# Attention outputs of batch 0 in four PSUM banks with its steps at other half steps, and the sums of x1 as 32-wide products

**Profile.** How to read it: one execution, slowest core, us unless ns; L and a number is a source line. 1 busy time by engine, 2 the same in 40 slices (tenths; PEclk the granted TensorE clock), 3 DMA queues, 4 the chain that set the end, 5 groups by cost and what they waited for, 6 DMA issues and landing times.

```text
span 2390.8 us, 33150 instructions
## 1 busy us (share of the span) xinstructions
PE 2341.3 (98%) x11488; PEld 1937.1 (81%) x11488; DVE 1647.4 (69%) x2754; ACT 1146.5 (48%) x1905; POOL 506.3 (21%) x528
## 2 busy tenths in 40 slices
PE   7879999999999999999999999999999999999998
PEld 6768888888888888888888888888888888888787
DVE  7867586685867758577585866858677585775643
ACT  5344454445454544454445454454545444554553
POOL 3331112122121222113121221221212221131200
PEclk9989999999999999999999999999999999999999
DMA  8153446354464544546445463444645445453342
GB/s 300 62 159 124 159 136 217 97 173 137 141 203 115 187 130 141 177 119 205 118 141 164 128 220 97 174 136 141 203 116 187 129 141 177 119 163 98 99 120 83
DMA packets 96983, 354.69 MB, mean 148 GB/s; under 512 B 11826, under 2 KB 11954, under 8 KB 86706
## 3 DMA queue, kind: packets, MB, share of 16 engines
q1 hardware_dynamic: 79922, 319.02, 38.2%
q0 software_dynamic: 16896, 33.56, 8.6%
HBM read 329.47 MB, written 23.07 MB: 147 GB/s over the span
## 4 chain that ended last, share of the span: by engine, by line
PE 92%; DVE 2%; issue 2%; ACT 1%; POOL 1%; POOLq 0%; DVEq 0%; ACTq 0%
PE acc L1186 28%; PE h_ps L1170 10%; PE h_ps L1172 9%; PE h_ps L1171 9%; PE m L1023 6%; PE m L1025 6%; PE m L1024 6%; PE m L1063 2%; PE m L1065 2%; PE m L1064 2%; PE m L1079 2%; PE m L1139 2%; PE m L1153 1%; PE m L1049 1%; PE m L1036 1%
## 5 line engine op out<-in xcount | busy, mean ns | idle before, releaser
L545 ACT ACTIVATE hid<-h_ps,b 128x512 f32<-128x512 f32 x253 | 174.4, 689 | 623.7 <-PE h_ps L1172 622.9
L1170 PE MATMUL h_ps<-x2T_hi,we_hi 128*128 128x512 f32 x1012 | 401.9, 397 | 1.3 <-DVE x2T_lo L874 1.3
L1186 PE MATMUL acc<-we_hi,h_hi 128*128 128x512 f32 x1008 | 400.9, 398 | 1.5 <-DVE h_lo L890 1.5
L890 DVE TENSOR_TENSOR h_lo<-hid,h_hi 128x512 fp32r<-128x512 f32 x252 | 224.0, 889 | 256.4 <-ACT h_hi L552 256.4
L1172 PE MATMUL h_ps<-x2T_hi,we_lo 128*128 128x512 f32 x1012 | 394.7, 390 | 0.0
L1171 PE MATMUL h_ps<-x2T_lo,we_hi 128*128 128x512 f32 x1012 | 393.9, 389 | 0.0
L1186 PE MATMUL acc<-we_hi,h_lo 128*128 128x512 f32 x1008 | 393.1, 390 | 0.0
L1186 PE MATMUL acc<-we_lo,h_hi 128*128 128x512 f32 x1008 | 392.8, 390 | 0.0
L880 DVE TENSOR_TENSOR we_lo<-raw,we_hi 128x1024 fp32r<-128x1024 f32 x256 | 318.6, 1245 | 35.8 <-ACT we_hi L535 35.7
L485 ACT ACTIVATE e_f<-m,sb_qkv,scale 128x512 f32<-128x512 f32 x120 | 93.5, 780 | 484.2 <-PE m L1025 483.2
L1023 PE MATMUL m<-xT_hi,wq 128*128 128x512 f32 x684 | 268.8, 393 | 8.8 <-DVE wq L659 8.5
(11 more groups left out here) (227 smaller groups left out, 3656.5 us busy)
## 6 DMA issues: line engine op xcount, KB each, us to landing
raw<-in_w SPq DMA_DIRECT2D x256, 512.0 KB, 4.1
wq<-wq_scratch SPq DMA_DIRECT2D x168, 512.0 KB, 3.4
x<-in_x_tok SPq DMA_DIRECT2D x16, 1024.0 KB, 5.5
x<-in_b_proj POOLq DMA_DIRECT2D x16, 1024.0 KB, 15.1
ctx_T<-in_ctxT SPq DMA_DIRECT2D x16, 1024.0 KB, 8.3
ctx_tok<-in_ctx_tok SPq DMA_DIRECT2D x16, 1024.0 KB, 4.8
x<-in_b POOLq DMA_DIRECT2D x16, 1024.0 KB, 11.6
out_dram<-x SPq DMA_DIRECT2D x15, 1024.0 KB, 4.8
```

The source lines that it names most:

```text
L545: act.activation(hid[:, f % 2, :], up_bank(b, f)[:, :], ACT.Relu, bias=b1[:, b % 2, f:f + 1]).then_inc(h_done, 1)
L890: dve.tensor_tensor(h_part(h_lo, xT_lo, b, f), hid[:, f % 2, :], h_part(h_hi, xT_hi, b, f).bitcast(F32), ALU.subtract).then_inc(hlo_done, 1)
L1170: pe.matmul(ps, we_hi[:, g % NW, js], x2T_hi[:, j, :], start=(j == 0), stop=False)
L1186: last = pe.matmul(acc[t][:, :], hx[:, f % 2, ts], wx[:, g % NW, C:], start=(f == 0 and n == 0), stop=(f == FC - 1 and n == 2))
```

**Timings so far.**

| what | value |
|---|---|
| time, median of 3 runs | 2390.39 us (2389.59 to 2393.25) |
| the profiled execution, its span | 2392.42 us, 2390.8 us |
| TensorE busy, share of the span | 2341.3 us, 98% |
| VectorE busy | 1647.4 us, 69% |
| ScalarE busy | 1146.5 us, 48% |
| GpSimd busy | 506.3 us, 21% |
| 60 to 110 us: TensorE busy, VectorE busy, granted clock | 46.05 us, 40.35 us, 0.97 |
| 110 to 130 us: the same | 9.73 us, 16.43 us, 0.66 |
| 130 to 150 us: the same | 15.26 us, 9.49 us, 0.66 |
| 300 to 400 us: the same | 99.94 us, 77.27 us, 1.00 |

**Computes.**

```python
x = layernorm(x + linear_attention(x))         # qkv, elu+1, cumulative sums over tokens, denominator, projection
x = layernorm(x + channel_attention(x, ctx))   # per head of 128 channels: x^T ctx over the 512 tokens, softmax, times ctx
x = layernorm(x + expert_ffn(x))               # one of 8 experts for a whole batch, chosen from mean(x) over tokens;
                                               # 512 -> 2048 -> 512 with relu
```

**Modification.** Three things change. The outputs of batch 0's channel attention go into four banks, one for each token tile, and the wait on the bank before falls away. Most steps of batch 0's channel attention are placed one to two half steps sooner, the first normalisation of batch 0 one later, and the split of batch 1's x into high and low parts two later (from half step 14 to 16). For all 16 batches the sums of x1 are made by 16 products with 32 columns of x_sum as weights, in place of four with 128.

```diff
--- before.py
+++ after.py
@@ -63,7 +63,7 @@
 
 
 JOB = [plan(*p) for p in ((0, 0, -12, -1), (1, 2, -9, 0), (2, 3, -3, 1), (4, 5, -1, 3), (5, 6, 1, 4), (6, 7, 2, 5), (10, 11, 4, 9), (11, 12, 6, 10), (12, 13, 7, 11), (14, 15, 8, 11), (15, 16, 10, 14), (16, 17, 12, 15))]
-SPLIT_1 = plan(-1, 14)
+SPLIT_1 = plan(-1, 16)
 LOAD_X = plan(17)
 LOAD_CTXT = plan(18)
 LOAD_XT = plan(20)
@@ -76,20 +76,20 @@
 PROJECT = plan(25, 23)
 CTX_SUM = plan(26, 24)
 SPLIT_X = plan(29, 27)
-NORM_1 = plan(31, 29)
+NORM_1 = plan(31, 30)
 GRAM = plan(33)
-SCORES = plan(34)
-CTX_ROW = plan(35)
-X_SUM = plan(36)
-EXPS = plan(39)
-WEIGH = plan(40, 40, 41)
-TURN = plan(43, 44, 44)
-CONST = plan(44, 46, 45)
-ATTEND = plan(45, 46, 46)
-NORM_2 = plan(51, 52, 52)
-MEAN = plan(54, 56, 55)
-ROUTE = plan(56, 57, 57)
-CHOOSE = plan(57, 58, 56)
+SCORES = plan(34, 32)
+CTX_ROW = plan(35, 33)
+X_SUM = plan(36, 34)
+EXPS = plan(39, 37)
+WEIGH = plan(40, 38, 41)
+TURN = plan(43, 42, 44)
+CONST = plan(44, 44, 45)
+ATTEND = plan(45, 44, 46)
+NORM_2 = plan(51, 50, 52)
+MEAN = plan(54, 54, 55)
+ROUTE = plan(56, 55, 57)
+CHOOSE = plan(57, 56, 56)
 FFN = plan(64, 62)
 
 
@@ -219,7 +219,7 @@
             return (acc if a == 1 else AB)[j % 2]
 
         def out_bank(c, t):
-            return acc[2 + t % 2] if c == 0 else M2
+            return (acc[2], acc[3], H_PS, M2)[t] if c == 0 else M2
 
         def numer(a):
             return X[NX - 1] if a == 1 else y
@@ -1091,7 +1091,9 @@
 
                 pe.wait_ge(cb_done, c + 1)
                 for h in range(XH):
-                    last = pe.matmul(col_ps[:, h, :], x_sum[:, h * P:h * P + P], ones[:, 0:SUM], start=True, stop=True)
+                    for k in range(0, P, SEG):
+                        last = pe.matmul(col_ps[k:k + SEG, h, :], x_sum[:, h * P + k:h * P + k + SEG], ones[:, 0:SUM],
+                                         start=True, stop=True)
                 last.then_inc(sx_mm, 1)
 
             def means(e):
@@ -1132,8 +1134,6 @@
                     pe.wait_ge(kb_done, c + 1)
                 elif c > 0:
                     pe.wait_ge(res2_done, TT * c + t)
-                elif t > 1:
-                    pe.wait_ge(res2_done, t - 1)
                 ps = out_bank(c, t)
                 for h in range(XH):
                     last = pe.matmul(ps[:, h * P:h * P + P], ctx_T[:, h, t * P:t * P + P], aT[:, h, :], start=True, stop=True)
```

**Forecast.** It took TensorE as full from the first feed-forward block on, with gains only in its earlier waits and the sums of x1. 0.2 - 0.7 + 1.9 + 0.9 + 3.0 gave about 5 us gained, 2385.5 us, range 2378 to 2392.

**Outcome.** The kernel needs nearly the same time, 0.31% less.

The changed kernel takes 2383.89 us (2382.71 to 2385.39, 8 runs); the kernel before took 2391.03 us (2389.59 to 2393.25) in its 8 runs. The ratio is 0.9969, with a 95% interval of 0.9961 to 0.9978: 7.1 us or 0.3% faster.

What follows compares the result with a forecast made beforehand.

Steps and rivals of the forecast that it cites:

- The sums: Sums of x1, on full TensorE in every batch: 0.81 us each falls to 0.6 us, about 3 us gained over 16.
- The strongest way to the other side: Sums keep the denominators' pitch, 16 times 0.25 us lost; longer wait at 99 us costs 4 us: 2395.5 us (slower: 0.08).
- The later split of batch 1's x: Start-up: split leaves the way of batch 0's last keys; the 4.00 us wait before the denominators starts earlier, 0.9 us gained.
- The expert logits ahead of VectorE's low parts: Before the routing product: the 2.90 us wait mostly goes and the projection starts sooner, 1.9 us gained.
- The four banks: Batch 0's output tiles: the 2.50 us wait before the third goes, but little lies on the path, 0.2 us gained.
- The earlier attention steps: Batch 0, scores to second normalisation: VectorE's work only permuted, wait for batch 1's third value product grows, 0.7 us lost.

**Why the prediction was right in its direction and short in its size.**

The main cause of the measured outcome is that the sums of x1 lie side by side. The change was forecast at 2385.5 us, about 5 us gained, and measured 2383.89 us, 7.1 us gained. With 16 products of 32 columns for these sums in place of four of 128, and nothing else changed, the kernel took 2385.83 us, 5.2 of the 7.1 us. These products go to four groups of 32 PSUM partitions. With the whole change, but the same products written to one group, their block took 1.20 us in place of 0.46 us and the kernel 2395.36 us, slower than before the change (2391.05 us beside it). Since TensorE is busy without a gap in the steady state, every tenth of a microsecond there is paid 16 times.

- **The sums, forecast at 0.2 us a batch and 3 us in all: mechanism right, size too small.** The 32-wide block was put at 0.6 us, between the 0.81 us of the 128-wide form and nothing. It measured 0.38 us from its start to that of the next product, with 0.09 us lost ahead of it, so 0.34 us a batch; 16 times that is 5.4 us, and the runs show 5.2 us. The step that failed is the estimate of 0.6 us: it was taken down from the denominators' block, 32 instructions with 128 moving columns in 1.08 us, and stayed too near to it. That block too goes to four groups of partitions in turn (s in its inner loop), so the two differ in the moving columns, and a quarter of the columns took less than half of the time.
- **The strongest way to the other side, that the 32-wide instructions keep the denominators' pitch: not borne out.** 32 instructions with 32 moving columns took 0.46 us where the denominators take 1.08 us with 128. Only in one group of partitions did the same work take as long, 1.20 us. Its other half, that TensorE's longer wait at 99 us costs 4 us more at the low clock, came out smaller: with the attention steps put back the moments of the second normalisation came 1.0 us sooner. In two further kernels with the earlier steps, one with the old logits and one with the old sums, the clock fell once more, and these moments came 2.5 and 1.5 us later than in the changed kernel; 0.9 of the 2.5 us had arisen before.
- **The later split of batch 1's x, forecast at 0.9 us: right in kind, its size open.** With the split alone the denominators of batch 0 started 1.38 us sooner, a wait of 1.32 us ahead of them having gone, and the first feed-forward product 1.89 us sooner, in one execution of each kernel. The medians of the runs differ by 0.3 us, which does not settle it.
- **The expert logits ahead of VectorE's low parts, forecast at 1.9 us: right.** From the moments of the second normalisation to batch 1's projection it took 11.38 us with the logits sooner and 13.30 us with only them put back, and every other trace has the one or the other to 0.01 us.
- **The four banks, forecast at 0.2 us: right that it is little.** The wait of 2.50 us before the third output tile went, and TensorE's wait behind the tiles grew from 7.08 us to 9.84 us in the kernel that has the whole change but the old attention steps. Its moments came at 122.87 us; in the kernel with the later split alone, which has two banks, they came at 122.92 us. The banks alone were not run.
- **The earlier attention steps, forecast to lose 0.7 us: right in sign, low in size.** Putting them back, with all else as in the change, moved the moments 1.0 us forward and the first feed-forward product 1.6 us, and gave 2381.61 us, 2.3 us below the changed kernel. TensorE's wait for batch 1's third value product was forecast to grow from 2.75 to some 6 us and measured 5.52 us. What was overlooked is that VectorE then waits 2.7 us for TensorE's inner products of the scores, with the value product that would fill the time placed behind. That this wait makes the loss is read from the traces and was not tried by itself.

Added up from the timelines, batch 0's part is about 1.9 us from the split and 1.9 us from the logits, less 1.6 us for the attention steps; 0.6 of this 1.6 us arose behind the start of the projection, where the clock rose sooner. The runs show it as 1.1 us (the whole change without the new sums against the kernel before) or 1.9 us (the whole change against the new sums alone), each a difference of medians whose runs spread over some 2 to 3 us. The forecast had 2.3 us here. The total came nearer than its terms partly by luck: the sums fell short by 2.2 us, and batch 0 was put 0.4 to 1.2 us too high.

The Trainium skill, page TensorE: Matmul & The Clock Gate, section Part 3: Packing small matmuls — row/col tiling, says that matmuls placed on different 32 by 32 tiles of the array run concurrently, and gives 2.38 times for three column tiles of 512 moving columns. The traces agree on the concurrency: four column groups against one gave 1.20 / 0.46 = 2.6 times here, with 32 moving columns.

What stays open: in the fourth batch TensorE waited 0.7 us for the reciprocals of the denominators in all three profiled kernels with 128-wide sums and in none of the five with 32-wide ones, the one-group kernel included. The batch with this wait took 146.0 us where others took 145.1 us, so up to 0.9 us of the 5.2 us may come from that one place. Why the wait goes was not tried.

**What to carry to other kernels.**

Look for small products on the engine that is full, and count them over the whole run: a block of 0.8 us in each of 16 batches gave 5.2 us here, and all that the same change moved in the start-up 1 to 2 us. Here narrow products paid when their outputs lay in different groups of 32 partitions (0.46 us for the block); in one group they cost more than the wide ones (1.20 against 0.97 us). Where a busy engine works through a fixed order, taking one chain sooner can leave it waiting for that chain's input, so put the step where its input has just come, with other ready work ahead of it.

**What the runs showed of the hardware that had not been expected.**

In these rows VectorE's time of one instruction depends on what GpSimd does beside it, and on the number of its inputs in SBUF. The timeline of GpSimd (POOL) in the changed kernel:

```profile
105.63 2.33 POOL L408 TENSOR_TENSOR diag<-ident,parts 128x1024 fp32r<-128x1024 f32 x1
...
115.17 5.88 POOL L444 TENSOR_TENSOR x<-x,const_b 128x512 f32<-128x512 f32 x4 [7.21 <-ACT const_b L588]
```

The timeline of VectorE (DVE) in the changed kernel:

```profile
105.52 0.69 DVE L850 TENSOR_TENSOR a_v<-a_v 128x512 f32<-128x512 f32 x1
106.13 2.39 DVE L693 SCALAR_TENSOR_TENSOR q<-e_f,r_f 128x512 f32<-128x512 f32 x1
108.55 0.69 DVE L700 TENSOR_TENSOR xT_raw<-q,k_sum 128x512 f32<-128x512 f32 x1
...
116.94 1.75 DVE L710 TENSOR_TENSOR x<-q,kv_sum 128x512 f32<-128x512 f32 x1
118.61 0.68 DVE L761 TENSOR_TENSOR x<-acc,x 128x512 f32<-128x512 f32 x1
119.32 0.69 DVE L740 BATCH_NORM_STATS2 stats<-x 128x6 f32<-128x512 f32 x1
```

L693, with two inputs in SBUF, took 2.39 us beside the diagonal product of GpSimd (105.63 to 107.96 us); L700, also with two, took 0.69 us right behind it, with GpSimd at rest. L710 took 1.75 us during GpSimd's additions. L761, with one input in PSUM, and L740, with one input, kept their 0.68 and 0.69 us during the same additions. L850, with two inputs in SBUF but begun 0.11 us ahead of the diagonal product, kept its 0.69 us. The Trainium skill, page GPSIMD Engine Reference, section 1. Specifications, says that GpSimd shares its SBUF interfaces with VectorE and contends with VectorE's instructions that have two SBUF inputs. These rows agree.

A second thing is that the clock of the start-up differed between kernels that do the same there. TensorE waited 5.2 to 5.5 us ahead of batch 1's third value product in the changed kernel, in the one that differs from it only in the logits at their old steps, and in the one that differs only in the old 128-wide sums. Its products then took 0.63 us each at the lower of the clock's two levels, 1.2 GHz. The granted clock rose to the upper, 2.4 GHz (products of 0.39 us), 6.1 us after the first of them in the changed kernel but 3.1 and 2.7 us after it in the other two. The two thus came sooner to the next wait, for ScalarE's `r_f`, and it was longer: 1.99 and 2.12 us against 0.56 us. Behind the longer wait the granted clock fell again and products of 0.63 us follow; behind the shorter one it stayed (1.00 from 108 to 116 us). The timeline of TensorE in the changed kernel:

```profile
106.63 0.43 PE L1025 MATMUL acc<-x2T_hi,we_lo 128*128 128x512 f32 x1
...
110.11 0.50 PE L1023 MATMUL acc<-x2T_hi,h_hi 128*128 128x512 f32 x1 [0.56 <-ACT r_f L486]
110.45 0.40 PE L1024 MATMUL acc<-x2T_lo,h_hi 128*128 128x512 f32 x1
```

The same places with the logits at their old steps:

```profile
104.54 0.39 PE L1024 MATMUL acc<-x2T_lo,we_lo 128*128 128x512 f32 x1
...
111.01 0.52 PE L1023 MATMUL acc<-x2T_hi,h_hi 128*128 128x512 f32 x1 [1.99 <-ACT r_f L486]
111.34 0.61 PE L1024 MATMUL acc<-x2T_lo,h_hi 128*128 128x512 f32 x1
```

Each kernel has one profiled execution, so whether the rise goes with the kernel or with the execution is not shown. Gains of 1 us in this start-up are read from the timelines of several kernels rather than from one span.
